# The output stage of a graph-attention layer in fp16 halves, and other shares of gathered chunks per stage

### What does this kernel compute?

```python
Q = relu(x @ Wq + bq);  V = x @ Wv + bv
Q = relu(layer_norm(Q));  H = sum(Q, axis=1) ** 2
m = (max(H) - min(H)) * 2;  H = pi / (2 * m) * H
cosQ = Q * cos(H);  sinQ = Q * sin(H)
out  = cosQ @ (cosQ.T @ V) + sinQ @ (sinQ.T @ V)
norm = cosQ @ sum(cosQ, axis=0)[:, None] + sinQ @ sum(sinQ, axis=0)[:, None] + 1e-10
gcn  = segment_sum((x @ Wg)[src] * dinv[src] * dinv[dst], dst) + bg
y = relu(layer_norm(out / norm + gcn + V, gamma, beta))
result = layer_norm(x + y)
```

### Which lines change?

- The schedule: Q and V 6 steps a tile (5.8 before), cosine 3 (2.9), sine 2.8 (2.7), output 7 (7.4). The output stage now starts at step 533.
- Q is turned by PE transposes of both fp16 halves into fp16 places of one PSUM bank; ScalarE copies all 1024 columns at once; `o_split` is gone.
- The moments and the column sums are kept as fp16 halves, so all 24 products and 8 norm matmuls of a tile are fp16. Their scale is a power of two found at run time: the largest column sum of Q (two columns of ones more in `cs`) is found by `bound_moments` at `COS_END + 3`, spread by a matmul at +5, and used by `set_scales` at +6. `moments_hi(0)` moves to +7 and the low halves (`moments_lo(0)`) to +8, past the next chunks and into the sine stage.
- The squares of bg (ScalarE, once, in the first stage) join V's squares.

```diff
     def qv_at(t):
-        return 29 * (min(t, V_FIRST) - QV_RING) // 5 + 3 * max(0, t - V_FIRST)
+        return 6 * (min(t, V_FIRST) - QV_RING) + 3 * max(0, t - V_FIRST)
...
-        return COS_AT + 29 * t // 10
+        return COS_AT + 3 * t
...
-        return SIN_AT + 27 * t // 10
+        return SIN_AT + 14 * t // 5
...
-        return OUT_AT + 37 * n // 5
+        return OUT_AT + 7 * n
...
+                if t == 3:
+                    act.wait_ge(s["bias_loaded"], 48)
+                    act.activation(one_hot[:, 0:4, :].rearrange("p a n -> p (a n)"), bias_raw, ACT.Square,
+                                   accum_out=column(row_v_square, TILES)).then_inc(s["bg_squared"], 1)
...
             def moments_hi(sweep):
+                act.wait_ge(s["scales_set"], 1)
                 for b in range(B):
                     act.wait_ge(s["moment_ready"], 4 * sweep + b + 1)
-                    act.activation(weights[:, 2 * sweep, b, :], stage[:, 2 + b, :], ACT.Copy, scale=moment_down)\
+                    act.activation(moments_f16[:, 2 * sweep, b, :], stage[:, 2 + b, :], ACT.Copy, scale=moment_scale)\
                         .then_inc(s["moment_hi"], 1)
 
             def o_round(n, slot):
                 act.wait_ge(s["o_turned"], done(n))
                 act.wait_ge(s["o_products"], freed(n, 2))
-                act.copy(operands[:, 2 * slot, :], turned_banks[slot][:, :]).then_inc(s["o_hi"], 1)
+                act.copy(operands_f16[:, slot, :], turned_parts(slot)).then_inc(s["o_hi"], 1)
...
-                if q == COS_END:
+                if q == COS_END + 7:
                     moments_hi(0)
...
+            dve.memset(cs[:, :, 4:6], 1.0)
...
-                    link(dve.tensor_scalar(moment_sums[:, :], moment_sums[:, :], 1.0 / (UP * UP * UP), None, ALU.mult))
-                    split_sums = moment_sums[:, :].rearrange("p (b c) -> p b c", c=2)
-                    link(dve.tensor_copy(sums[:, :, 0:2], split_sums))
-                    link(dve.tensor_tensor(sums[:, :, 2:4], split_sums, plain(sums[:, :, 0:2]), ALU.subtract))
-                    link(dve.tensor_scalar(moment_sums[:, :], moment_sums[:, :], moment_up, None, ALU.mult))
...
+                    link(dve.tensor_scalar(moment_sums[:, :], low_sums[:, :], 1.0 / (UP * UP * UP), moment_up,
+                                           ALU.mult, ALU.mult))
+                    dve.tensor_reduce(small[:, 0:1], parts[:, :, 4], AX.X, ALU.max).then_inc(s["colsum_ready"], 1)
...
+            def bound_moments():
+                dve.wait_ge(s["colsum_turned"], 1)
+                link(dve.tensor_reduce(small[0:1, 1:2], banks[2][0:1, 0:P], AX.X, ALU.max))
+                link(dve.tensor_scalar(small[0:1, 2:3].bitcast(I32), small[0:1, 1:2].bitcast(I32), 23, 23,
+                                       ALU.arith_shift_right, ALU.arith_shift_left))
+                link(dve.tensor_scalar(small[0:1, 2:3], small[0:1, 2:3], 2.0 ** -40, None, ALU.max))
+                dve.reciprocal(small[0:1, 3:4], small[0:1, 2:3]).then_inc(s["scale_ready"], 1)
+
+            def set_scales():
+                dve.wait_ge(s["scale_spread"], 1)
+                link(dve.tensor_copy(small[:, 4:6], banks[2][:, 0:2]))
+                link(dve.tensor_scalar(moment_scale, small[:, 5:6], 0.25, None, ALU.mult))
+                link(dve.tensor_scalar(product_scale, small[:, 12:13], small[:, 4:5], 4.0 / (UP * UP), ALU.mult, ALU.mult))
+                link(dve.tensor_scalar(norm_scale, small[:, 4:5], 2.0 ** -34, None, ALU.mult))
+                link(dve.tensor_scalar(low_sums[:, :], low_sums[:, :], small[:, 5:6], 16.0, ALU.mult, ALU.mult))
+                split_sums = low_sums[:, :].rearrange("p (b c) -> p b c", c=2)
+                link(dve.tensor_copy(sums[:, :, 0:2], split_sums))
+                dve.tensor_tensor(sums[:, :, 2:4], split_sums, sums[:, :, 0:2], ALU.subtract).then_inc(s["scales_set"], 1)
+
+            def moments_lo(sweep):
+                dve.wait_ge(s["scales_set"], 1)
+                if sweep == 1:
+                    dve.wait_ge(s["m_hi"], done(2 * TILES - 1))
+                    link(dve.tensor_scalar(cos_sin_n, cos_sin[:, :], norm_scale, None, ALU.mult))
                 for b in range(B):
                     dve.wait_ge(s["moment_hi"], 4 * sweep + b + 1)
...
-            def o_split(n, slot):
-                dve.wait_ge(s["o_hi"], done(n))
-                dve.tensor_tensor(operands[:, 2 * slot + 1, :], turned_banks[slot][:, :],
-                                  plain(operands[:, 2 * slot, :]), ALU.subtract).then_inc(s["o_split"], 1)
...
                 if q == COS_END:
                     moments(0)
+                if q == COS_END + 3:
+                    bound_moments()
+                if q == COS_END + 6:
+                    set_scales()
+                if q == COS_END + 8:
+                    moments_lo(0)
...
                 if q == SIN_END:
                     moments(1)
-                    o_split(0, 0)
+                    moments_lo(1)
...
-                            pe.matmul(banks[7][:, 4 * b:4 * b + 4], part, angles, start=False, stop=False,
+                            pe.matmul(banks[7][:, 8 * b:8 * b + 6], part, angles, start=False, stop=False,
                                       skip_group_check=True)
...
+            def turn_colsum():
+                pe.wait_ge(s["colsum_ready"], 1)
+                pe.matmul(banks[2][0:1, 0:P], small[:, 0:1], ident[:, :], start=True, stop=True)\
+                    .then_inc(s["colsum_turned"], 1)
+
+            def spread_scale():
+                pe.wait_ge(s["scale_ready"], 1)
+                pe.matmul(banks[2][:, 0:2], ones[:, :], small[0:1, 2:4], start=True, stop=True)\
+                    .then_inc(s["scale_spread"], 1)
+
             def o_turn(n, slot):
 
-                pe.wait_ge(s["o_split"], freed(n, 2))
+                if n == 0:
+                    pe.wait_ge(s["scales_set"], 1)
+                pe.wait_ge(s["o_hi"], freed(n, 2))
                 pe.wait_ge(s["o_norm_ready"], freed(n, 2))
-                for b in range(B):
-                    block, cols = turned_banks[slot][:, b * P:(b + 1) * P], slice(b * P, (b + 1) * P)
-                    hi, lo = halves(q_tile(n))
-                    pe.matmul(block, hi[:, cols], ident_h[:, :], start=True, stop=False)
-                    last = pe.matmul(block, lo[:, cols], ident_h[:, :], start=False, stop=True)
+                for half, part in enumerate(halves(q_tile(n))):
+                    for b in range(B):
+                        last = pe.transpose(turned_parts(slot)[:, half * D + b * P:half * D + (b + 1) * P],
+                                            part[:, b * P:(b + 1) * P], ident_h[:, :])
                 last.then_inc(s["o_turned"], 1)
 
             def o_pairs(slot, blocks):
-                hi, lo = operands[:, 2 * slot, :], operands[:, 2 * slot + 1, :]
+                hi, lo = operands_f16[:, slot, 0:D], operands_f16[:, slot, D:2 * D]
...
             def o_product(which, slot, blocks):
-                pairs = [(f, (weights[:, 2 * which, b, :], weights[:, 2 * which + 1, b, :]))
+                pairs = [(f, (moments_f16[:, 2 * which, b, :], moments_f16[:, 2 * which + 1, b, :]))
...
+                if q == COS_END + 2:
+                    turn_colsum()
+                if q == COS_END + 5:
+                    spread_scale()
```

More of the change, by code:

```diff
@@ L112, in build_layer @@
         nodes = sb("nodes", [P, TILES * D], F32)
+        with nc.sbuf_tensor("moments_f16", [P, 4, B, D], F16) as moments_f16:
+            pass
         weights = sb("weights", [P, 4, B, D], F32R)
@@ L143, in build_layer @@
         ident_h = sb("ident_h", [P, P], F16)
-        row_v_square = sb("row_v_square", [P, TILES], F32)
+        row_v_square = sb("row_v_square", [P, TILES + 1], F32)
         cos_sin_v = sb("cos_sin_v", [P, 2 * TILES], F32)
@@ L151, in build_layer @@
         moment_sums = sb("moment_sums", [P, 8], F32)
-        sums = sb("sums", [P, B, 4], F32R)
-        cs = sb("cs", [P, TILES, 4], F16)
+        sums = sb("sums", [P, B, 4], F16)
+        cs = sb("cs", [P, TILES, 6], F16)
         low_sums = sb("low_sums", [P, 2 * B], F32)
@@ L163, in build_layer @@
         ln_eps = small[:, 15:16]
-        v_factor, moment_up, moment_down = small[:, 11:12], small[:, 13:14], small[:, 14:15]
+        v_factor, moment_up = small[:, 11:12], small[:, 13:14]
+        cos_sin_n = cos_sin_v[:, :]
+        moment_scale, product_scale, norm_scale = small[:, 6:7], small[:, 7:8], small[:, 8:9]
         part = lambda n, w=COLS: nodes[:, n * COLS:n * COLS + w]
@@ L257, in build_layer @@
             "extra_ready", "gcn_summed", "v_summed", "spread_step", "extremes_turned",
-            "factor_spread", "cs_split", "o_split", "o_normed", "o_root1", "o_stats2",
+            "factor_spread", "cs_split", "o_normed", "o_root1", "o_stats2",
             "o_root2", "variance_linked", "factors_linked", "norm_linked", "mix_linked",
```

(20 more changed lines are left out.)

15 lines of the change are left out of this document (7 added, 8 removed).

### What does the profiler show before the change?

One profiled execution on the slowest core, in us unless ns is written; L12 is line 12 of the kernel. 1 busy time (PEld: TensorE's weight loads), 2 busy tenths in 40 slices (PEclk: granted clock), 3 DMA queues, 4 the chain that ended last, 5 costly groups with the idle time before them and its releaser, 6 DMA issues.

```text
span 1520.7 us, 24731 instructions
## 1 busy us (share of the span) xinstructions
PE 1454.1 (96%) x7987; PEld 919.8 (60%) x7987; DVE 1016.1 (67%) x2768; ACT 555.2 (37%) x1245; POOL 921.1 (61%) x971
## 2 busy tenths in 40 slices
PE   4999998999999998999998999989999999999995
PEld 3676776666666663444443444457767776777673
DVE  6999776777677887444445444457777777777775
ACT  3444775444343564111112121123333333333332
POOL 0000122767776776777776777767777777777772
PEclk9999999999999998999999999999999999999998
DMA  5212586999999988889887888879999999989994
GB/s 189 70 64 63 202 299 245 304 304 307 312 307 301 304 282 261 281 267 290 260 292 245 282 282 283 261 230 306 292 293 301 300 294 292 314 276 315 287 292 130
DMA packets 159217, 398.26 MB, mean 262 GB/s; under 512 B 23764, under 2 KB 24660, under 8 KB 159080
## 3 DMA queue, kind: packets, MB, share of 16 engines
q0 software_dynamic: 71120, 236.74, 50.4%
q1 hardware_dynamic: 59388, 107.73, 21.4%
q10 hardware_dynamic: 28572, 52.13, 9.1%
HBM read 332.39 MB, written 64.12 MB: 261 GB/s over the span
## 4 chain that ended last, share of the span: by engine, by line
PE 89%; DVE 7%; ACT 2%; issue 1%; DMA 1%; ACTq 0%; DVEq 0%; SPq 0%
PE bank L1248 21%; PE bank L1249 19%; PE bank L1250 19%; PE bank L1331 13%; PE bank L1333 12%; DVE stage L897 3%; PE bank L1459 1%; DVE operands L906 1%; PE bank L1446 1%; PE bank L1447 1%; DMA nodes<-in_L_gnn_Wg 1%; ACT squares_out L546 1%; PE bank L1281 1%; ACT operands L533 0%; PE bank L1408 0%
## 5 line engine op out<-in xcount | busy, mean ns | idle before, releaser
L492 POOL DMA_INDIRECT gathered<-scaled_g,index_slots x612 | 615.6, 1006 | 228.6 <-issue 141.4
L1248 PE MATMUL bank<-weights,operands 128*128 128x512 f32 x784 | 397.7, 507 | 5.7 <-DVE operands L912 5.7
L492 POOL DMA_INDIRECT pairs<-scaled_g,index_slots x270 | 271.2, 1005 | 102.4 <-issue 60.9
L1249 PE MATMUL bank<-weights,operands 128*128 128x512 f32 x784 | 310.8, 396 | 0.0
L1250 PE MATMUL bank<-weights,operands 128*128 128x512 f32 x784 | 310.7, 396 | 0.0
L1331 PE MATMUL bank<-gathered,one_hot 128*128 128x512 f16 x612 | 238.0, 389 | 8.0 <-DVE one_hot L1007 8.0
L1333 PE MATMUL bank<-gathered,one_hot 128*128 128x512 f16 x612 | 234.5, 383 | 0.0
L1007 DVE TENSOR_SCALAR one_hot<-iota_bf,dst_in_tile,gathered 128x128 bf16<-128x128 bf16 x612 | 183.3, 325 | 68.4 <-PE bank L1333 59.5
L1248 PEld LDWEIGHTS bank<-weights,operands 128*128 128x128 f32 x784 | 149.2, 190 | 68.4 <-DVE operands L912 6.1
L667 ACT ACTIVATE operands_f<-operands,cos_sin_v 128x512 f16<-128x512 f32 x98 | 70.3, 721 | 297.6 <-PE bank L1250 296.7
L1250 PEld LDWEIGHTS bank<-weights,operands 128*128 128x128 f32 x784 | 147.9, 189 | 36.4
(11 more groups left out here) (218 smaller groups left out, 2277.7 us busy)
## 6 DMA issues: line engine op xcount, KB each, us to landing
operands_raw<-in_x_turned SPq DMA_DIRECT2D x98, 256.0 KB, 3.8
operands<-values SPq DMA_DIRECT2D x98, 256.0 KB, 4.7
scaled_g<-pairs SPq DMA_DIRECT2D x49, 260.0 KB, 2.9
values<-stage ACTq DMA_DIRECT2D x49, 256.0 KB, 3.6
combine<-own_rows_plus_values SPq DMA_DIRECT2D x49, 256.0 KB, 5.1
gcn_plus_values<-combine ACTq DMA_DIRECT2D x48, 256.0 KB, 4.1
stage<-gcn_plus_values SPq DMA_DIRECT2D x48, 256.0 KB, 5.4
stage<-in_x SPq DMA_DIRECT2D x48, 256.0 KB, 4.5
```

The source lines that it names most:

```text
L492: pool.indirect_dma_start(out=row_ring[chunk_number(seq, k) % RING], out_offset=None, in_=table, in_offset=bass.IndirectOffsetOnAxis(ap=in ...
L1248: pe.matmul(out_ap, a_hi, b_hi, start=start and n == 0, stop=False, skip_group_check=True)
L1249: pe.matmul(out_ap, a_hi, b_lo, start=False, stop=False, skip_group_check=True)
```

### How long did it take before?

| | us |
|---|---|
| median of 3 runs | 1522.71 (1521.74 to 1524.12) |
| the profiled execution | 1522.56 |
| its span | 1520.7 |

### What was predicted before the run?

TensorE bounds the kernel before; GpSimd's gathers would bound the changed output stage. Restart 1008.9, resume 1.30 later, 457.0 of gathers, last chunk 1474.0, then 16.7 and 1.9: 1492.6, said as 1493 us; eight-in-ten range 1468 to 1507.

### Faster or slower?

Run time went down by 1.8%.

The changed kernel takes **1495.93 us**, the median of 8 runs (1492.47 to 1497.89), against 1522.99 us for the kernel before, also of 8. The ratio is **0.982** with a 95% interval of 0.9807 to 0.9832. The profiled execution took 1496.31 us with a span of 1494.5.

The account below looks back on a forecast made before the run.

Parts of the forecast that it names:

- The output tile on TensorE: One output-stage tile on TensorE, fp16, 7 chunks: 8.81 us; 1.06 us a tile saved, 52 us in 49 tiles.
- 1.344 us a gather: GpSimd's pace in the output stage, pauses and surplus chunks included: 340 gathers take 457.0 us.
- The start of the output stage: TensorE restarts after the sine stage with chunk 528 at 1008.9 us.
- Between the moment stages: Cosine to sine: 3.2 us less VectorE work there, 2.0 us given back, net -1.2 us.
- sine to output: Before the output stage: the first split goes, one small scaling comes, -0.5 us.
- From the last gather to the last chunk: End of the output stage: landing 5.1 us and 1.7 for issue, one-hot and its turn; 1467.2 to 1474.0.
- Each costs TensorE 0.43 where it goes, the same off it: 16 chunks moved: +6.9 us on TensorE before the output stage, the same off that stage.
- 24 us are forfeited: Output stage: by TensorE alone the run would take 1468.9 us; waiting for gathers loses 24 us of that gain.
- (a): Output stage: TensorE stays the bound, GpSimd needing 1.26 us a gather; 1469 us, chance 0.14.
- (b): Output stage: DMA is short, staying at 290 to 299 GB/s; middle 1505 us, chance 0.14.
- (c): Output stage: TensorE, starved a little in every tile, drops to its lower clock; 1561 us, chance 0.04.
- (d): Output stage: fp16 products and norm loads bring nothing; 1521 us, no change, chance 0.03.

### Why was the prediction right, and where it was not?

1493 was forecast, 1495.9 measured, in the range and in the likeliest case's own range. The mechanism, TensorE's gain cut short by the gathers, is shown by three runs: 12.8 us go when GpSimd has fewer gathers, 13.3 with the bytes kept, and 10.6 come back with 16 more gathers in the stage. But the closeness owes something to errors that cancel:

- **The output tile on TensorE**, forecast 8.81 us: 8.85 in the tile shown, where the transposes cost 0.45 for eight, the norm pairs 0.05, the products 0.216 each. In the run with fewer gathers, where TensorE is the bound, the mean is 8.90, the surplus chunks included, against 10.11 before. With 0.17 for the 0.4 chunks taken off, that is 1.04 us saved where 1.06 was forecast. Right, and so is where it came from.
- **1.344 us a gather.** This is the term that was mis-sized: 1.325 in the profiled execution of the changed kernel. Over 340 gathers 0.019 is 6.5 us. Part of it is that execution: the same pace, from the gather with which GpSimd resumes at the start of the stage to the last, is 1.333 with the old shares, 1.331 with the later mixing and 1.341 with more chunks moved. The prediction thought of the one-hots as what makes gathers long. The table above shows that they do nothing of the kind; a gather is long when it starts inside one of three VectorE instructions with two wide (128x512) SBUF inputs. About as many start inside them in the changed kernel (69) as before (63), but only 24 are long in place of 42, and 33 to 35 in the three other runs just named, so how the two engines' steps fall together decides. The removed split, which the prediction rightly took to hold back no gather, has 14 gathers of the window starting inside it in the kernel before, of 946 ns in the mean.
- **The start of the output stage**, forecast 1008.9: chunk 528 started at 1016.36, 7.5 us late. Half of it, 3.8, is there at the first chunk. In the kernel before:

```profile
275.21 0.39 PE L1331 MATMUL bank<-gathered,one_hot 128*128 128x512 f16 x1
```

and in the changed kernel, with the start of the output stage:

```profile
278.97 0.59 PE L1368 MATMUL bank<-gathered,one_hot 128*128 128x512 f16 x1 [4.06 <-DVE one_hot L1023]
...
1016.36 0.61 PE L1368 MATMUL bank<-gathered,one_hot 128*128 128x512 f16 x1 [4.69 <-DVE one_hot L1023]
```

  The window that begins with the first of these chunks has a granted clock of 0.72:

```profile
278.00:290.00 12.00, 11.03 (x37) 7.05 (x38) 9.66 (x29) 6.68 (x18) 4.92 (x5) 0.72 0.58 173
```

  Ahead of the first chunk VectorE waits twice for stores of its own rows, 8.1 us in all against 2.8 before, while the first thirteen gathers run freely. Another 3.0 us are lost at the lower clock behind that wait: from the first chunk to the cosine stage it is 335.0 us, where 329.4 before and 2.6 for six chunks make 332.0. The last 0.8 lie between the cosine and the output stage. The schedule of the first tiles is the same in both kernels, and over all profiled executions the first chunk starts between 275.2 and 279.0 us, so most of this is how one execution differs from another. The three with the old arithmetic lie at 275.2 to 275.9 and the eleven with the new at 275.8 to 279.0, so the change may have a small part in it; that was not tested. The late start and the quicker gathers cancel, and that is luck: the last gather started at 1468.06, forecast 1467.2.
- **Between the moment stages**, forecast -1.2 us net, and **sine to output**, forecast -0.5. The kernel before with the new shares has the same schedule: against it, chunk 237 to 385 takes 203.0 us in place of 206.2, and chunk 385 to 528 199.4 in place of 197.5. So 3.2 us go and 1.9 come back, 1.4 of them in the wait at the ninth step: -1.3 for a forecast of -1.7. Nearly right.
- **From the last gather to the last chunk**, forecast 6.8 us: 9.7. Two steps are wrong. The landing was put at the median of 5.1 us, but the last two gathers take 7.5 us with the later mixing and took 8.0 in the kernel before; with the mixing later, 8.9 us are left. And the wait of tile 47's mixing was missing, with its cause: the shares decide at which step the last but one tile needs rows that are only just combined.
- **"Each costs TensorE 0.43 where it goes, the same off it"**: nearly right. With the old arithmetic 16 chunks cost 7.4 and 8.2 us ahead of the output stage in the two runs, and took 0.43 each off its tiles. What the prediction left out is again the wait at the end, which makes the shares alone 8 us slower. With the fp16 arithmetic they gain 10.6. The two parts of the change do not add up: -17 for the arithmetic alone, +8 for the shares alone, -27 for both.
- **"24 us are forfeited"** to the gathers: 12.8 to 13.3 were. A TensorE-bound kernel of this form took 1483.2, and 1478.3 with the mixing later; forecast 1468.9. In the trace of the latter the stage starts 2.2 us late (1011.1) and lasts 448.2 us where 441.4 were forecast: 3.1 for two waits at its end, 1.1 because a tile saves 1.04 us and not 1.06, the rest about what the lower clock behind the waits costs.
- **The signs.** GpSimd hardly blocked, 305 GB/s, norm pairs of 0.05 us: as forecast. TensorE's waits in the stage, forecast at 20 us or more in many short pieces, are 13 with 14.3 us in all, half of it the one at the end.
- **The rivals.** (a) falls: GpSimd is blocked for 1.0 us of 380. (b) falls: 324 GB/s went through with the bytes kept. (c) falls: the clock stays at 1.00 from 1060 to 1440 us, with the waits there at most 1.5 us long. The Trainium skill ("TensorE: Matmul & The Clock Gate", Part 4: PE-mode transpose) would have the transposes at the lower level; in this trace eight take 0.45 us inside the stream of matmuls, and 0.85 where the matmuls beside them run at the lower level, so here they run at the level of the matmuls around them. (d) falls by the tile above.

### What carries over to other kernels?

When the busiest engine is relieved, compute the pace per unit of work of the next one from its waits, with its pauses in, before the gain is booked; here the gathers kept back 13 of the 40 us that the form with TensorE as the bound gave. Where stages share a steady stream of work, put more of it where the others are slack, once the stream is what binds: here that gained 10.6 us, where the same shift with TensorE as the bound gained nothing and met a wait of its own at the end. And look at the last unit of a stage: what it waits for may become due before it can be there.

### What did the runs show of the hardware?

- fp32r against fp16 on TensorE: a product of 512 columns costs about 0.216 us in fp16, and a pair of norm matmuls, each with weights of its own, 0.05 us; with fp32r the whole tile took 1.06 us more, weight loads being 188 to 190 ns against 97 and 98 each.
- A gather of 128 rows takes GpSimd 0.95 us and 0.30 of pause, also beside 324 GB/s of DMA. One that starts while VectorE works on an instruction with two SBUF inputs of 128x512 takes up to 1.47 us (means of 1.10 to 1.25 in four traces); one that was already at work took 0.95. 98 added VectorE additions with two SBUF inputs cost 13.6 us more than 98 with an input in PSUM.
- A stall of 2.9 us left TensorE's clock alone here (matmuls of 0.39 us after it), those of 4.7 and 7.2 us did not (0.61). The length of one stall does not decide it alone: in the run with the later mixing matmuls of 0.61 us followed a stall of 2.2 us that came soon after two of 1.7 and 0.9.
- Eight fp16 transposes of 128x128 into PSUM took 0.45 us at the higher clock level and 0.85 at the lower.
